# Decoder layer on one core: the attention loop rewritten as four rounds per step, with eight stages instead of seven and one shift transfer instead of four

## The chip, the cores and the metric

The kernel runs on one core of a Trainium2 chip. The metric is the device time in microseconds (us), the median of three runs. In rows, PE is TensorE's matmuls, PEld its weight loads, DVE is VectorE, ACT ScalarE, POOL GpSimd, and SP the engine that issues the transfers.

## The reference, cut to what matters

x is 16 sequences of 128 tokens with 256 features. Three layers follow each other: a recurrent mixer with ternary weights, cross attention, and a feed-forward network, each followed by a layer norm. The change touches the attention:

```
q = rope(x @ Wq)   -> 32 heads of 8      (one sequence: 128 x 256)
k, v = split(ctx @ Wkv)                  (128 keys)
k = rope(k)
w = softmax(q @ k.T / sqrt(8))           (32 heads of 128 x 128)
x = layernorm(x + (w @ v) @ Wout + bout)
```

## The kernel before, in words

A tile is one sequence (16 of them). Each engine has its own instruction stream, written out by hand; semaphores join them. `Pipeline` calls a step function with a list of tiles: stage `lag` works on tile s - lag at step s. The mixer has steps of its own over pairs of sequences (8 pairs, 6 stages). Its last steps are interleaved with the first attention steps (`BESIDE`), and the last four attention steps with the first feed-forward steps (`FEED`). Steps 8 to 15 of the attention are a hardware loop with four steps in its body; the others are unrolled.

What one tile goes through in attention:

- **context, keys_values, keys, queries.** PE transposes the context (L1024), multiplies it with Wkv (L1032, 2 matmul records of 512 columns), ACT copies the keys out (L844), POOL rotates them in four operations (L754 to L758 into `RK`), DVE casts them into `KA` (L919), POOL adds the low part (L785), and SP issues a DMA transpose to `kt` (L720). The queries take the same way without the product (L758, L930, L795, L730).
- **logits.** Heads are packed in four groups of 32 partitions. A chunk c (of four) is 8 heads: 8 matmuls of 32 rows (L1048) that use two of the four row groups, into one buffer of two PSUM banks, `ps_L`. DVE takes the row maxima of a chunk (L943), and only then may the next chunk be written.
- **maxima.** DVE negates (L952), PE transposes (L1059), DVE copies to `MT` (L961), and SP moves them with four transfers (L709, the tile is `region_t<-MT`) into the rows of QT that shift the logits.
- **logitsT.** Once these have landed, 8 matmuls a chunk (L1074) write the shifted, transposed logits into `ps_P`, two other banks. ACT takes their exponential into `PB` (L864), and only then may the next chunk be written.
- **values, sums, heads, output.** PE multiplies with the values (L1090, 16 records a chunk), ACT copies out (L873), PE transposes (L1103), DVE divides (L970, L979), PE transposes (L1114), ACT copies (L882), PE multiplies with Wout (L1124), DVE adds the residual (L988).
- **norm.** POOL scales the sums (L804, L805), ACT squares (L891), POOL makes the deviation (L814, L816), DVE normalizes (L997).

Logits and logitsT are separate calls in the before kernel, in different places of the PE stream. In the text, L(t, c) is chunk c of the logits of tile t, and LT the transposed one.

Of the kernel before, what the change touches and what calls it, by code (L numbers as in the profile page):

```python
# [25 lines left out]
ACT = mybir.ActivationFunctionType  # L26
# [587 lines left out]
def attention_layer(nc, ctx, res, ctx_in, B, S, D, H, HD):  # L614
# [8 lines left out]
    R = P // 4  # L623
# [4 lines left out]
    NB = 4  # L628

# [60 lines left out]
    def sync(sp):  # L690
        def step(ph, *ts):
# [40 lines left out]
            keys(2)  # L732
            shifts(3)
            context(0)
            queries(1)
        return step

    def gpsimd(pool):
# [21 lines left out]
        def step(ph, *ts):  # L760
# [56 lines left out]

            keys_low(1)
            means(5)
            queries(0)  # L820
            deviation(5)
            queries_low(0)
            keys(0)
        return step

    def scalar(act):
        def step(ph, *ts):
# [29 lines left out]
            def exp(lag, c):  # L857

                t = ts[lag]
                if t is None:  # L860
                    return
                act.wait_ge(LT_done, NCH * t + c + 1)
                wait(act, pv_done, NCH * t + c - 1)
                act.activation(PB[c % 2][:], ps_P, ACT.Exp, scale=exp_scale[:, 0:1]).then_inc(exp_done, 1)  # L864
# [28 lines left out]

            context(0)
            exp(3, 1)
            variance(5)
            exp(3, 2)
            keys(0)
            values(0)
            heads(4)  # L900
            exp(3, 3)
            sums(3)
            exp(2, 0)
        return step

    def vector(dve):
        dve.wait_ge(filled, 4)

        def step(ph, *ts):
# [44 lines left out]
            def maxima(lag):  # L954
# [5 lines left out]
                wait(dve, shift_in, 64 * t)  # L960
# [39 lines left out]
            normal(6)  # L1000
            reciprocal(4)
            rowmax(2, 3)
            negate(2)
            heads(4)
            maxima(2)
            queries(0)
            rowmax(1, 0)
            rowmax(1, 1)
            residual(4)
            keys(0)  # L1010
            rowmax(1, 2)
        return step

    def tensor(pe):
        def step(ph, *ts):
# [18 lines left out]
            def logits(lag, c):  # L1034

                t = ts[lag]
                if t is None:
                    return
                i = (ph - lag) % NB
                if c == 0:  # L1040
                    pe.wait_ge(QT_in[i % 2], landed(t, i % 2))
                    pe.wait_ge(KT_in[i % 2], landed(t, i % 2))
                wait(pe, max_done, NCH * t + c)
                n, j = slots(c)
                for k in range(4):
                    for b in range(2):
                        rows = slice(R * (j + b), R * (j + b) + R)
                        ins = pe.matmul(ps_L[:, b, k], QT[i][rows, n + k], KT[i][rows, n + k], start=True, stop=True,  # L1048
                                        tile_position=(R * (j + b), 0))
                ins.then_inc(L_done, 1)  # L1050
# [10 lines left out]
            def logitsT(lag, c):  # L1061

                t = ts[lag]
                if t is None:
                    return
                i = (ph - lag) % NB
                if c == 0:
                    pe.wait_ge(shift_in, 64 * t + 64)
                wait(pe, exp_done, NCH * t + c)
                n, j = slots(c)  # L1070
                for k in range(4):
                    for b in range(2):
                        rows = slice(R * (j + b), R * (j + b) + R)
                        ins = pe.matmul(ps_P[:, b, k], KT[i][rows, n + k], QT[i][rows, n + k], start=True, stop=True,  # L1074
                                        tile_position=(R * (j + b), 0))
                ins.then_inc(LT_done, 1)

            def values(lag, c):

                t = ts[lag]  # L1080
                if t is None:
                    return
                if c == 0:
                    pe.wait_ge(V_done, t + 1)
                    wait(pe, PO_done, t)
                pe.wait_ge(exp_done, NCH * t + c + 1)
                for e in range(2):
                    for g in range(4):
                        h = HC * c + 2 * g + e
                        ins = pe.matmul(ps_v[R * g:R * g + R, c], V[(ph - lag) % NB][:, h],  # L1090
                                        PB[c % 2][:, g // 2, 2 * (g % 2) + e],
# [34 lines left out]

            context(0)
            logits(2, 3)
            logitsT(3, 1)
            keys_values(0)  # L1130
            values(3, 0)
            logitsT(3, 2)
            maxima(2)
            heads(4)
            logits(1, 0)
            values(3, 1)
            logitsT(3, 3)
            values(3, 2)
            logits(1, 1)
            output(4)  # L1140
            values(3, 3)
            logits(1, 2)
            logitsT(2, 0)
            sums(3)
        return step

    def fill_values(pool, i):
# [6 lines left out]
                steps=Pipeline(B, 7, NB, 2), NCH=NCH, V_filled=V_filled, X2_done=X2_done, rq_done=rq_done, MT_done=MT_done, max_done=max_done,  # L1154
# [288 lines left out]
def decoder_layer(nc, x, ctx_in, pos, Wi, Wf, Wg, Wo, gnw, Wq, Wkv, Wout, bout, w_gate, w_up, w_down, out):  # L1443
# [6 lines left out]
    with ExitStack() as ctx:  # L1450
# [37 lines left out]
        BESIDE = 3  # L1488
# [7 lines left out]
        with nc.Block() as block:  # L1496
# [14 lines left out]
            def _(pool):  # L1511
# [19 lines left out]
                mixer["steps"].at(mix, M_END)  # L1531
                for k in range(BESIDE):
                    mixer["steps"].at(mix, M_END + 1 + k)
                    if k < 2:
# [203 lines left out]
```

## Time and profile before

| | us |
|---|---|
| median of 3 runs | 392.71 |
| lowest, highest | 390.38, 393.35 |
| span of the profiled execution (first to last instruction) | 388.1 |
| PE busy in it | 276.8 |
| DVE busy | 287.3 |
| ACT busy | 236.9 |
| POOL busy | 219.2 |

The profile has no time of its own for this execution beside its span; the span is 4.6 us below the median of the runs. Busy shares are means over stages that have different limits: the mixer (to about 118 us), the mixer's end beside the attention's first steps (to about 176 us), the steady attention (to about 272 us), its end (to about 315 us), and the feed-forward network. So each stage is read by itself.

### The profile page before, as it was taken

What the parts mean: (1) busy time and instruction counts of PE and PEld (TensorE: products, weight loads), DVE (VectorE), ACT (ScalarE), POOL (GpSimd) and SP (SyncE); (2) the same over time, 40 slices, a digit from 0 to 9 for tenths busy, and PEclk for the clock granted to TensorE, in tenths of its full rate; (3) what the DMA queues carried; (4) which work ended last, traced back from release to release, by engine and by line L of the source; (5) the groups of instructions that cost most, each with busy time, mean ns of one, the idle gap of its engine ahead of it and who ended that gap; (6) DMA issues with size and microseconds to landing.
All of it is one profiled execution on the core that took longest, in us unless ns stands there. A gap on an engine that the chain in (4) does not pass through costs nothing.

```text
span 388.1 us, 9850 instructions
## 1 busy us (share of the span) xinstructions
PE 276.8 (71%) x3140; PEld 176.7 (46%) x3140; DVE 287.3 (74%) x643; ACT 236.9 (61%) x485; POOL 219.2 (56%) x531
## 2 busy tenths in 40 slices
PE   0262652757757258688999999999897666989862
PEld 0131432535545135455566555555564333555441
DVE  4945899997894344477888888888754349999982
ACT  4349254515676033276777677777737428899993
POOL 5301255564687684566888877888501114576773
PEclk9986588869999657699999999999859669999998
DMA  7992000000000131345333435343300000010111
GB/s 198 329 294 47 0 3 0 0 1 0 0 3 0 27 63 28 63 51 77 64 64 65 64 71 83 70 85 66 58 2 3 0 2 0 14 43 27 41 42 54
DMA packets 53042, 20.38 MB, mean 53 GB/s; under 512 B 42256, under 2 KB 52240, under 8 KB 53008
## 3 DMA queue, kind: packets, MB, share of 16 engines
q1 hardware_dynamic: 53008, 19.95, 23.4%
q8 instruction: 18, 0.29, 0.3%
q14 instruction: 16, 0.13, 0.1%
HBM read 9.32 MB, written 2.10 MB: 29 GB/s over the span
## 4 chain that ended last, share of the span: by engine, by line
PE 26%; DVE 13%; POOL 11%; issue 10%; ACT 4%; DMA 2%; SPq 2%; DVEq 1%; POOLq 0%; ACTq 0%
PE psum L1090 7%; DVE M L943 5%; PE psum L1074 4%; PE psum L1048 4%; PE psum L1032 3%; PE psum L1392 3%; PE psum L1124 3%; ACT PB L864 2%; SPq L709 2%; DVE region_q L1367 2%; DMA region_t<-MT 1%; PE psum L1114 1%; DMA kt<-KA 1%; DVE fxabs L1417 1%; DVE KA L919 1%
## 5 line engine op out<-in xcount | busy, mean ns | idle before, releaser
L943 DVE TENSOR_REDUCE M<-psum 128x8 f32<-128x1024 f32 x64 | 77.6, 1213 | 24.4 <-PE psum L1048 24.1
L864 ACT ACTIVATE PB<-psum,exp_scale 128x1024 f32<-128x1024 f32 x64 | 71.6, 1118 | 23.2 <-PE psum L1074 23.1
L1090 PE MATMUL psum<-PB,region_g 128*32 128x128 f32 x1024 | 43.9, 292 | 0.3 <-ACT PB L864 0.3
L1392 PE MATMUL psum<-FW,FXT 128*128 128x512 f16 x128 | 31.2, 388 | 7.5 <-DVE FXT L1372 5.5
L1090 PEld LDWEIGHTS psum<-PB,region_g 128*32 128x32 f32 x1024 | 25.4, 113 | 20.3 <-issue 16.6
L1048 PE MATMUL psum<-kt,region_t 32*128 32x128 f16 x512 | 27.0, 227 | 9.8 <-DVE M L943 7.5
L1074 PE MATMUL psum<-region_t,kt 32*128 32x128 f16 x512 | 26.0, 221 | 4.2 <-ACT PB L864 2.8
L1048 PEld LDWEIGHTS psum<-kt,region_t 32*128 32x128 f16 x512 | 15.4, 97 | 24.2 <-DVE M L943 14.2
L873 ACT ACTIVATE PO<-psum 128x512 f32<-128x512 f32 x16 | 9.6, 597 | 24.8 <-PE psum L1090 24.8
L1335 ACT ACTIVATE region_q<-psum,gs 128x512 f32<-128x512 f32 x32 | 20.5, 681 | 6.2 <-PE psum L1392 6.1
L1367 DVE TENSOR_TENSOR region_q<-region_q,psum 128x512 f32<-128x512 f32 x32 | 20.8, 684 | 2.5 <-PE psum L1392 1.1
L1392 PEld LDWEIGHTS psum<-FW,FXT 128*128 128x128 f16 x128 | 11.6, 100 | 23.5 <-issue 6.8
L1074 PEld LDWEIGHTS psum<-region_t,kt 32*128 32x128 f16 x512 | 15.7, 95 | 13.0 <-ACT PB L864 7.4
L382 PE MATMUL psum<-ident,U 128*128 128x128 f16 x32 | 4.0, 262 | 24.6 <-DVE U L282 17.8
L1124 PE MATMUL psum<-WoutS,ATT 128*128 128x256 f32 x64 | 20.9, 456 | 0.5 <-ACT ATT L882 0.5
L1032 PE MATMUL psum<-WkvS,CT 128*128 128x512 f32 x32 | 19.0, 676 | 2.4 <-ACT CT L835 2.4
L1376 DVE TENSOR_REDUCE habs<-region_q 128x1024 f32 (+1 forms) x16 | 19.5, 1217 | 0.2
L1349 ACT ACTIVATE region_q<-region_q,hq 128x1024 f16<-128x1024 f32 x16 | 18.4, 1148 | 1.8 <-POOL hq L1316 1.7
L247 ACT ACTIVATE SH<-H 128x512 f32<-128x512 f32 x8 | 5.0, 630 | 22.6 <-DVE H L340 22.6
L373 PE MATMUL psum<-WqS,X1T 128*128 128x256 f32 x64 | 18.8, 446 | 0.0
L785 POOL TENSOR_TENSOR KA<-RK,KA 128x256 f16<-128x256 f32 x16 | 10.7, 671 | 12.1 <-DVE KA L919 12.1
L795 POOL TENSOR_TENSOR QA<-RQ,QA 128x256 f16<-128x256 f32 x16 | 10.8, 672 | 12.0 <-DVE QA L930 11.6
(211 smaller groups left out, 787.4 us busy)
## 6 DMA issues: line engine op xcount, KB each, us to landing
X<-in_x_dram SPq DMA_DIRECT2D x4, 512.0 KB, 6.5
out_dram<-X SPq DMA_DIRECT2D x16, 128.0 KB, 1.7
region_k<-in_L_ffn_w_gate_dram SPq DMA_DIRECT2D x1, 1024.0 KB, 11.3
region_k<-in_L_ffn_w_up_dram SPq DMA_DIRECT2D x1, 1024.0 KB, 9.9
region_k<-in_L_ffn_w_down_dram SPq DMA_DIRECT2D x1, 1024.0 KB, 11.0
CS<-in_ctx_dram SPq DMA_DIRECT2D x16, 64.0 KB, 1.9
region_t<-MT SPq DMA_DIRECT2D x64, 2.0 KB
region_w<-in_L_attn_Wi_dram SPq DMA_DIRECT2D x1, 256.0 KB, 3.8
```

The lines of the kernel that those rows point to most:

```text
L373: ins = pe.matmul(ps_y[:, k], X1T[:, k, j], WqS[:, j], start=(j == 0), stop=(j == DC - 1))
L864: act.activation(PB[c % 2][:], ps_P, ACT.Exp, scale=exp_scale[:, 0:1]).then_inc(exp_done, 1)
L943: dve.tensor_reduce(M[:, j:j + 2, n:n + 4], ps_L, AX.X, ALU.max).then_inc(max_done, 1)
L1032: pe.matmul(ps_kv, CT[:], WkvS[:], start=True, stop=True).then_inc(kv_done, 1)
L1048: ins = pe.matmul(ps_L[:, b, k], QT[i][rows, n + k], KT[i][rows, n + k], start=True, stop=True, tile_position=(R * (j + b), 0))
L1074: ins = pe.matmul(ps_P[:, b, k], KT[i][rows, n + k], QT[i][rows, n + k], start=True, stop=True, tile_position=(R * (j + b), 0))
L1090: ins = pe.matmul(ps_v[R * g:R * g + R, c], V[(ph - lag) % NB][:, h], PB[c % 2][:, g // 2, 2 * (g % 2) + e], start=(e == 0), stop=(e == 1) ...
L1124: ins = pe.matmul(ps_y, ATT[:, n], WoutS[:, n], start=(n == 0), stop=(n == DC - 1))
L1335: act.activation(SG[:, half(n)], ps_gate[n], ACT.Silu, scale=gs[:, n, col(t1_)]).then_inc(sg_done[n], 1)
L1367: dve.tensor_tensor(hh[:, half(n)], SG[:, half(n)], ps_up[n], ALU.mult).then_inc(hh_done[n], 1)
L1376: dve.tensor_reduce(habs[:, col(t1_)], hh, AX.X, ALU.max, apply_absolute_value=True).then_inc(habs_done, 1)
L1392: ins = pe.matmul(psx[n], XT[:, c], w[c][:, half(n)], start=(c == 0), stop=(c == DC - 1))
```

## The change

The order of the calls within a step is new on all engines. On PE a logits chunk c of one tile and a logitsT chunk r of the next older tile are one call, `both`: for each k two matmuls of the first and two of the second, on the other two row groups. The logitsT chunks go in the order 1, 0, 3, 2 so that their row groups are always the ones that the logits chunk leaves free. There are eight stages instead of seven: keys_values has lag 1 instead of 0, logits lag 2 and 3 instead of 1 and 2, logitsT lag 3 and 4 instead of 2 and 3. `MT` moves in one transfer to the four rows of QT. The first attention step stands after the mixer's step `M_END` instead of one later, so that the attention ends beside the same mixer slot.

```diff
+    ORDER = (1, 0, 3, 2)
...
-                for j in range(4):
-                    sp.dma_start(QT[i][R * j + 3 * HD:R * j + 3 * HD + 1, :, :],
-                                 MT[NT * j:NT * j + NT, :]).then_inc(shift_in, 16)
+                sp.dma_start(QT[i][3 * HD:3 * R + 3 * HD + 1:R, :, :], MT[:]).then_inc(shift_in, 16)
...
-            keys(2)
             shifts(3)
-            context(0)
             queries(1)
+            keys(1)
...
+            means(6)
+            keys(1)
+            queries_low(1)
             keys_low(1)
-            means(5)
             queries(0)
-            deviation(5)
-            queries_low(0)
-            keys(0)
+            deviation(6)
...
+            exp(4, 1)
+            keys(1)
+            exp(4, 2)
+            values(1)
+            exp(4, 3)
+            heads(5)
             context(0)
...
+            rowmax(3, 3)
+            negate(3)
+            residual(6)
+            queries(1)
+            maxima(3)
+            rowmax(2, 0)
+            reciprocal(5)
+            heads(5)
+            keys(1)
+            rowmax(2, 1)
+            normal(7)
+            rowmax(2, 2)
...
+            def both(lag, c, lagT, r):
...
+                if t is not None:
+                    if c == 0:
+                        pe.wait_ge(QT_in[i % 2], landed(t, i % 2))
+                        pe.wait_ge(KT_in[i % 2], landed(t, i % 2))
+                    wait(pe, max_done, NCH * t + c)
+                if tT is not None:
+                    if r == 0:
+                        pe.wait_ge(shift_in, 16 * tT + 16)
+                    wait(pe, exp_done, NCH * tT + r)
                 n, j = slots(c)
+                nT, jT = slots(ORDER[r])
                 for k in range(4):
+                    if t is not None:
+                        for b in range(2):
+                            rows = slice(R * (j + b), R * (j + b) + R)
+                            ins = pe.matmul(ps_L[:, b, k], QT[i][rows, n + k], KT[i][rows, n + k], start=True,
+                                            stop=True, tile_position=(R * (j + b), 0))
+                    if tT is not None:
+                        for b in range(2):
+                            rows = slice(R * (jT + b), R * (jT + b) + R)
+                            insT = pe.matmul(ps_P[:, b, k], KT[iT][rows, nT + k], QT[iT][rows, nT + k], start=True,
+                                             stop=True, tile_position=(R * (jT + b), 0))
...
+            both(3, 3, 4, 1)
+            values(4, 0)
+            keys_values(1)
+            both(2, 0, 4, 2)
+            maxima(3)
+            values(4, 1)
+            sums(5)
+            both(2, 1, 4, 3)
+            values(4, 2)
+            heads(5)
             context(0)
...
+            both(2, 2, 3, 0)
+            values(4, 3)
+            output(5)
```

PE, one steady step, before (psum<-kt,region_t is a chunk of logits, psum<-region_t,kt one of logitsT, 32x128 the values):

```order
L1048 MATMUL psum<-kt,region_t 128x128 x8
L1074 MATMUL psum<-region_t,kt 128x128 x8
L1032 MATMUL psum<-WkvS,CT 128x512
L1090 MATMUL psum<-PB,region_g 32x128 x8
L1074 MATMUL psum<-region_t,kt 128x128 x8
L1059 MATMUL psum<-ident,MN 32x128
L1114 MATMUL psum<-ident,AT 128x128 x2
L1048 MATMUL psum<-kt,region_t 128x128 x8
```

Chunks of logits and of logitsT stand here in blocks of eight, with the values, Wkv's product and others between them.

PE, the first round of a steady step and the call behind it, now:

```order
L1052 MATMUL psum<-kt,region_t 128x128 x2
L1057 MATMUL psum<-region_t,kt 128x128 x2
L1052 MATMUL psum<-kt,region_t 128x128 x2
L1057 MATMUL psum<-region_t,kt 128x128 x2
L1052 MATMUL psum<-kt,region_t 128x128 x2
L1057 MATMUL psum<-region_t,kt 128x128 x2
L1052 MATMUL psum<-kt,region_t 128x128 x2
L1057 MATMUL psum<-region_t,kt 128x128 x2
L1086 MATMUL psum<-PB,region_g 32x128 x8
L1031 MATMUL psum<-WkvS,CT 128x512
```

The two chunks alternate in pairs, and Wkv's product stands behind the first chunk of values instead of ahead of it.

DVE, one steady step, before (M is the row maxima, KA and QA the casts, MN and MT the maxima's way, AT the division, y2sum the residual, r2std the norm):

```order
L997 TENSOR_SCALAR X<-X,n2mean,r2std 128x256
L970 RECIPROCAL rs<-psum 128x32
L943 TENSOR_REDUCE M<-psum 128x2x4
L952 TENSOR_SCALAR MN<-M 128x32
L979 TENSOR_TENSOR AT<-psum,rs 128x256
L961 COPY MT<-psum 32x128
L930 CAST QA<-RQ 128x32x16
L943 TENSOR_REDUCE M<-psum 128x2x4 x2
L988 SCALAR_TENSOR_TENSOR X,y2sum<-psum,X 128x256
L919 CAST KA<-RK 128x64x8
L943 TENSOR_REDUCE M<-psum 128x2x4
```

The keys' cast has three row maxima of the step ahead of it.

DVE, one steady step, now:

```order
L951 TENSOR_SCALAR MN<-M 128x32
L987 SCALAR_TENSOR_TENSOR X,y2sum<-psum,X 128x256
L929 CAST QA<-RQ 128x32x16
L960 COPY MT<-psum 32x128
L942 TENSOR_REDUCE M<-psum 128x2x4
L969 RECIPROCAL rs<-psum 128x32
L978 TENSOR_TENSOR AT<-psum,rs 128x256
L918 CAST KA<-RK 128x64x8
L942 TENSOR_REDUCE M<-psum 128x2x4
L996 TENSOR_SCALAR X<-X,n2mean,r2std 128x256
```

The cast of the keys (KA) now stands ahead of the second row maxima of a step instead of ahead of the last, and two of the four are no longer side by side.

POOL, a steady step, now (rkA to RK rotate the keys, rqA to RQ the queries of the next tile):

```order
L803 TENSOR_TENSOR n2mean<-y2sum,mean_factor 128x1
L804 TENSOR_TENSOR n2mean_r<-y2sum,mean_r_factor 128x1
L753 TENSOR_TENSOR rkA<-KS,kcos 128x256
L754 TENSOR_TENSOR rkB<-KS,ksin 128x128
L755 TENSOR_TENSOR rkB<-KS,ksin 128x128
L757 TENSOR_TENSOR RK<-rkA,rkB 128x256
L794 TENSOR_TENSOR QA<-RQ,QA 128x32x8
L784 TENSOR_TENSOR KA<-RK,KA 128x32x8
```

The keys' rotation stands right behind the scaling of the residual's sums; before, the queries' rotation, the deviation and the queries' low part stood between them.

## Rows read from the trace of the kernel before

**Rows 1.** Stretches: length, busy us of each engine, granted clock, DMA share, GB/s.
```profile
176.50:271.70 95.20, 90.83 (x1564) 56.16 (x1566) 81.77 (x142) 69.93 (x121) 77.35 (x154) 1.00 0.40 71
...
110.00:120.00 10.00, 6.14 (x46) 4.92 (x45) 9.23 (x27) 7.28 (x21) 7.15 (x19) 1.00 0.00 1
...
280.00:289.00 9.00, 8.33 (x96) 5.25 (x95) 3.65 (x5) 2.88 (x5) 0.63 (x3) 0.50 0.02 3
```

**Rows 2.** Timeline of PE, steady step: start, us, line, shapes [idle before].
```profile
252.12 1.13 PE L1032 MATMUL psum<-WkvS,CT 128*128 128x512 f32 x2
253.18 0.65 PE L1090 MATMUL psum<-PB,region_g 128*32 128x128 f32 x16
253.75 0.40 PE L1074 MATMUL psum<-region_t,kt 32*128 32x128 f16 x8
254.08 0.23 PE L1059 MATMUL psum<-ident,MN 128*32 128x128 f16 x1
...
256.74 1.13 PE L1124 MATMUL psum<-WoutS,ATT 128*128 128x256 f32 x4
...
260.09 0.40 PE L1048 MATMUL psum<-kt,region_t 32*128 32x128 f16 x8 [0.17 <-DVE M L943]
...
260.64 1.13 PE L1032 MATMUL psum<-WkvS,CT 128*128 128x512 f32 x2
```

**Rows 3.** Timeline of PE: 16 full-array matmuls of the same width.
```profile
150.03 1.06 PE L1227 MATMUL psum<-ident,region_w 128*128 128x128 f16 x16
```

**Rows 4.** Timeline of DVE in the steady step.
```profile
251.97 0.35 DVE L970 RECIPROCAL rs<-psum 128x32 f32<-128x32 f32 x1
252.24 1.16 DVE L943 TENSOR_REDUCE M<-psum 128x8 f32<-128x1024 f32 x1
253.43 0.31 DVE L952 TENSOR_SCALAR MN<-M 128x32 f16<-128x32 f32 x1
253.66 0.41 DVE L979 TENSOR_TENSOR AT<-psum,rs 128x256 f32<-128x256 f32 x1
254.44 0.21 DVE L961 COPY MT<-psum 32x128 f16<-32x128 f16 x1 [0.37 <-PE psum L1059]
...
255.04 1.23 DVE L943 TENSOR_REDUCE M<-psum 128x8 f32<-128x1024 f32 x1
...
258.04 0.42 DVE L988 SCALAR_TENSOR_TENSOR X<-psum,X 128x256 f32 x1
...
258.39 0.42 DVE L919 CAST KA<-RK 128x512 f16<-128x512 f32 x1
```

**Rows 5.** Timeline of ACT (one row) and POOL in the steady step.
```profile
255.20 0.38 ACT L844 ACTIVATE KS<-psum 128x256 f32<-128x256 f32 x1
...
255.75 0.62 POOL L754 TENSOR_TENSOR rkA<-KS,kcos 128x256 f32<-128x256 f32 x1
...
257.39 0.73 POOL L758 TENSOR_TENSOR RK<-rkA,rkB 128x256 f32<-128x256 f32 x1
...
259.52 0.19 POOL L804 TENSOR_TENSOR n2mean<-y2sum,mean_factor 128x1 f32 x1
```

**Rows 6.** Timeline of POOL and PE, the attention's first steps beside the mixer's last.
```profile
118.26 0.20 POOL L167 TENSOR_TENSOR t<-yvar,eps 128x2 f32<-128x2 f32 x1 [1.85 <-ACT junk L226]
...
139.32 2.07 PE L1032 MATMUL psum<-WkvS,CT 128*128 128x512 f32 x2 [1.13 <-ACT CT L835]
141.72 0.61 PE L1048 MATMUL psum<-kt,region_t 32*128 32x128 f16 x8 [0.33 <-DMA kt<-KA]
...
176.49 0.40 PE L1048 MATMUL psum<-kt,region_t 32*128 32x128 f16 x8 [0.71 <-issue]
```

**Rows 7.** Timeline: SP's four shift transfers, and PE's wait at the attention's end.
```profile
263.20 2.72 SPq L709 DMA_DIRECT2D region_t<-MT  x4
...
296.08 0.40 PE L1074 MATMUL psum<-region_t,kt 32*128 32x128 f16 x8 [0.42 <-DMA region_t<-MT]
```

**Rows 8.** The chain that ended last: start, us, what.
```profile
294.31 1.72 DMA region_t<-MT
```

More of the change, by code:

```diff
@@ L861, in exp @@
                     return
-                act.wait_ge(LT_done, NCH * t + c + 1)
-                wait(act, pv_done, NCH * t + c - 1)
-                act.activation(PB[c % 2][:], ps_P, ACT.Exp, scale=exp_scale[:, 0:1]).then_inc(exp_done, 1)
+                act.wait_ge(LT_done, NCH * t + r + 1)
+                wait(act, pv_done, NCH * t + r - 1)
+                act.activation(PB[r % 2][:], ps_P, ACT.Exp, scale=exp_scale[:, 0:1]).then_inc(exp_done, 1)
             def sums(lag):
@@ L892, in variance @@
                                accum_out=yvar[:, col(t)]).then_inc(var_done, 1)
-            context(0)
[L895 to L903, printed above, removed]
+            exp(4, 1)
[4 more added lines that the diff above has]
+            heads(5)
+            context(0)
+            variance(6)
+            exp(3, 0)
+            sums(4)
         return step
@@ L959, in maxima @@
                 dve.wait_ge(mT_done, t + 1)
-                wait(dve, shift_in, 64 * t)
+                wait(dve, shift_in, 16 * t)
                 dve.tensor_copy(MT[:], ps_m).then_inc(MT_done, 1)
@@ L1032, in keys_values @@
                 pe.matmul(ps_kv, CT[:], WkvS[:], start=True, stop=True).then_inc(kv_done, 1)
[L1034 to L1043, printed above, removed]
+            def both(lag, c, lagT, r):
+                t, tT = ts[lag], ts[lagT]
+                i, iT = (ph - lag) % NB, (ph - lagT) % NB
+                if t is not None:
[7 more added lines that the diff above has]
+                    wait(pe, exp_done, NCH * tT + r)
@@ L1052, in maxima @@
+                if t is not None:
+                    ins.then_inc(L_done, 1)
+                if tT is not None:
+                    insT.then_inc(LT_done, 1)
             def maxima(lag):
@@ L1059, in maxima, with values @@
                 pe.transpose(ps_m, MN[:].rearrange("p j t -> p (j t)"), ident16[:]).then_inc(mT_done, 1)
-            def logitsT(lag, c):
+            def values(lag, r):
                 t = ts[lag]
@@ L1065, in logitsT @@
                     return
[L1066 to L1083, printed above, removed]
+                c = ORDER[r]
+                if r == 0:
                     pe.wait_ge(V_done, t + 1)
                     wait(pe, PO_done, t)
-                pe.wait_ge(exp_done, NCH * t + c + 1)
+                pe.wait_ge(exp_done, NCH * t + r + 1)
                 for e in range(2):
@@ L1625, in _ @@
                 mixer["steps"].loop(dve, mix)
-                mixer["steps"].at(mix, M_END)
                 att = attn["vector"](dve)
                 for k in range(BESIDE):
-                    mixer["steps"].at(mix, M_END + 1 + k)
-                    ffw["first_bank"](dve, k)
+                    mixer["steps"].at(mix, M_END + k)
+                    if k > 0:
+                        ffw["first_bank"](dve, k - 1)
                     attn["steps"].at(att, k)
+                mixer["steps"].at(mix, M_END + BESIDE)
                 dve.wait_ge(mixer["x1_done"], NG)
@@ L1665, in _ @@
                 mixer["steps"].loop(pe, mix)
-                mixer["steps"].at(mix, M_END)
                 att = attn["tensor"](pe)
                 banks = mixer["banks_read"]
-                pe.wait_ge(banks["i"], NG)
-                pe.wait_ge(banks["g"], NG)
                 for k in range(BESIDE):
-                    mixer["steps"].at(mix, M_END + 1 + k)
-                    ffw["transposes"](pe, k)
+                    mixer["steps"].at(mix, M_END + k)
                     if k == 0:
                         pe.wait_ge(banks["ni"], NG)
+                    if k == 1:
+                        pe.wait_ge(banks["i"], NG)
+                        pe.wait_ge(banks["g"], NG)
                         pe.wait_ge(tables["v_in"], 8 * 16)
-                    if k == 1:
+                    if k > 0:
+                        ffw["transposes"](pe, k - 1)
+                    if k == 2:
                         pe.wait_ge(banks["f"], NG)
@@ L1684, in _ @@
                     attn["steps"].at(att, k)
-                mixer["steps"].at(mix, M_END + 1 + BESIDE)
+                mixer["steps"].at(mix, M_END + BESIDE)
                 pe.wait_ge(banks["h"], NG)
```

74 lines of the change are left out of this document (21 added, 53 removed).

## The prediction

> **What bounds the kernel now.** I read the stretches first, then one steady attention step engine by engine, then the attention's two ends. In the steady stretch PE is busy 90.83 of 95.20 us at clock 1.00, and DVE 81.77 [rows 1]. A step lasts 8.52 us (from 252.12 to 260.64), and in it PE stands still only for short waits such as the 0.17 us before a logits chunk [rows 2]. So PE's own sum bounds this stretch, with DVE close behind. What the reader is to see: the change can take PE work away, but DVE, POOL and the waits between them decide what is left of it. At the attention's end, from 280 to 289, the granted clock is 0.50, the lower of its two levels (1.2 GHz) [rows 1].
>
> **PE's part.** A chunk of 8 matmuls takes 0.33 us of PE until the next kind of matmul starts (253.75 to 254.08), two chunks behind each other 0.55 (260.09 to 260.64) [rows 2]. Within a chunk the last matmul starts about 0.40 - 0.21 = 0.19 us after the first, 27 ns apart, while full-array matmuls of the same width are (1.06 - 0.21)/15 = 56 ns apart [rows 3]: two row groups work at once. If four do, `both` costs what one chunk costs now, 0.33; if not, 0.55. I take 0.33. Per step that is 4 x 0.33 = 1.32 against 4 x 0.33 + 2 x 0.55 = 2.42 now, so PE's sum falls by 1.1 us, to some 7.1.
>
> **A steady step of the new kernel, round by round.** Time 0 is the start of its first `both`. PE: values from 0.33 (0.58 long, 253.18 to 253.75), Wkv from 0.91, its results at 0.91 + 1.13 = 2.04 [rows 2]. ACT copies the keys (0.38), done at 2.46. POOL rotates them in 2.37 (255.75 to 257.39 + 0.73) [rows 5]. But POOL has the scaling of the residual's sums in front, and waits there for DVE: row maxima from 0.44 (0.40 of `both`, and 0.04), negation at 0.44 + 1.19, residual 0.23 later, done with its accumulator at 2.3 [rows 4]; two scalings of 0.19 [rows 5] put the rotation at 2.65. Both ways end at RK = 5.04. DVE comes to the keys' cast earlier: 2.82 for the second row maxima (1.63 + 0.23 + 0.35 + 0.60 for the queries' cast and MT, 254.44 to 255.04), then 1.19 + 0.27 + 0.33 for the division gives 4.61 [rows 4]. It waits 0.43. Cast 0.42 and row maxima 1.23 end at 6.73; the fourth `both` starts at 6.78; PE then has 0.33 + 0.58 + 1.06 for the output, which is as long as Wkv's [rows 2], and starts the next step at 8.75. The last row maxima end before that: they can start at 7.23, when DVE has done the norm and `both` its work, and end at 8.46. ACT fits: its exponentials start at 0.44, 2.45, 4.56 and 7.23, each done before the `both` that needs its buffer.
>
> So the step is 8.75 us, where PE's sum alone would be 7.1. PE's gain becomes waiting: 0.6 us before the third `both` and 1.3 before the fourth. The keys' chain, which before ended with slack because their cast came two row maxima later, is the new bound. From tile 3 to tile 14 (11 steps) that is 96.3 us against 95.2 measured [rows 1]: **+1.1**.
>
> **Beside the mixer.** The queries' rotation of tile 0 moves ahead of POOL's mixer work at 118.26, where POOL waited 1.85 us [rows 6]. It takes 2.37 [rows 5], so the mixer's work starts about 0.5 later. The keys' low part and the next queries' rotation, 3 us of POOL, now stand ahead of the mixer's following step, so that step starts on POOL about 0.7 later. Yet its casts on DVE come some 3 us earlier, since DVE no longer waits for POOL to do the queries first, and the step's X and its transposes end 1.2 to 1.4 earlier. Wkv then doesn't wait 1.13 for the context's copy, which was made a step before, and tile 0's logits don't wait 0.33 for their keys [rows 6]. Sum for their first chunk: 1.3 + 1.1 + 0.3 = 2.7. The wait for the context's copy goes in the next two steps too (three such waits in all, 1.1 to 1.2 each), and 0.7 us of waiting before tile 3 (176.49) becomes about 0.2 [rows 6]. Together **-5.6** at tile 3. Bounds: 0, if POOL's later mixer work eats it, and -8, with every named wait gone (1.85 + 3 x 1.13 + 0.33 + 0.71 = 6.3) and DVE's earlier start kept in full.
>
> **The shift transfer.** Four issues take 2.72 us of SP; one should take a quarter, 0.68 [rows 7]. In steady steps the transfer has slack: MT at 3.0, landed at about 3.0 + 0.7 + 1.7 [rows 8] = 5.4, needed at 6.78; it costs nothing. If one issue with rows in four places took as long as four, it lands at 3.0 + 2.7 + 1.7 = 7.4, and the step is 0.6 longer; at best nothing is gained. I take nothing. At the end of the attention tile 15's transfer is on the chain: LT waited 0.42 for it after other work [rows 7], and its chunk now has nothing in front. I count 2.0 less for the issues, of which 0.6 is lost to the row maxima's place: **-1.4**.
>
> **The extra stage** adds a step but starts one mixer slot earlier, so tile by tile the slots are the same; its residual comes one step later than its output, but at the end the norm stands in the same slot as before. Cost 0, covered by the feed-forward's first steps.
>
> **The clock.** From 280 to 289, at 0.50, PE is busy 8.33 of 9.00 us and gets through 96 matmuls; the steady stretch does 1564 in 95.2, 148 in nine [rows 1]. So such a spell loses 9 x (1 - 96/148) = 3.2 us where PE bounds, a little less where it had slack: **3**. New: in every step PE is busy only about 1.8 of the 3.7 us between the second round's end and the fourth round. I expect one such spell more than now, in the steady stretch: **+3**.
>
> **Sum:** +1.1 - 5.6 - 1.4 + 3 = -2.9 on the profiled execution's span of 388.1, so 385.2. The runs' median stands 4.6 above this span; I keep the distance: 392.7 - 2.9 = 389.8 us. Within its own terms this case spans 387 to 392.5.
>
> A rule of the Trainium skill speaks against the side by side: "TensorE: Matmul & The Clock Gate", Part 1, says that from one matmul's start to the next there are never less than about 25 ns however small they are. The 27 ns above agree with it as well as with pairs of 56 ns. By this rule `both` would take 16 x 27 ns and the switch, 0.55, which is the third rival below.
>
> **Rivals.**
> - **The clock stays up** (0.20). For it: from 110 to 120 us PE was busy 6.14 of 10 us at clock 1.00, less than the 7.1 of 8.75 expected here [rows 1]. Then the spell's +3 is absent: 386.8.
> - **The keys' cast isn't late** (0.10), if POOL or the key copy is 0.4 us quicker than I add up; then DVE goes on at 4.61, the step is 8.32, and PE has no long pause: 386.8 - 11 x 0.43 = 382.1. Against it: both ways into POOL give the same 5.04.
> - **Four matmuls don't run at once** (0.13). `both` is 0.55, and two of them lie on the bounding ring (first and fourth): 0.44 a step, 4.8 in 11 steps: 394.6.
> - **Slower: the clock falls again and again** (0.17). Place: PE's pause before the fourth round, in every one of some 12 steps. Price 3 us a spell; from four spells on the kernel is more than 1% slower: 386.8 + 4 x 3 = 398.8. For it: the clock did fall at the end of the steady stretch, when PE began to wait more; against: the steady stretch kept 1.00 throughout, the wait of 0.71 before tile 3 within it or at its edge [rows 1, 6].
> - **The start brings nothing** (0.05): POOL's mixer work, 0.5 to 0.7 later, holds back the rest: 389.8 + 5.6 = 395.4. The change then does to PE what it says, and the time stays.
>
> **Numbers.** My forecast has 0.35. Range 382.5 to 398: it leaves out about 1 in 10 on each side. A measurement of this kernel tells 1% (3.9 us) from no change, its three runs being 3.0 apart. Faster by over 1% (under 388.8): 0.10 of the forecast's case, the first two rivals and a part of others, 0.40. Within 1%: 0.25 of the forecast, 0.10 of the third rival, 0.05 of the last, 0.40. Slower: 0.20.
>
> **What would show it.** Right: steps of 8.6 to 8.9 us; DVE's KA cast idle before it for POOL's RK, 0.3 to 0.5; PE's idle time before the logits up to above 1.5 us a step, released by DVE M; the 16 matmuls of `both` starting within 0.25; tile 0's first logits near 139 and tile 3's near 171; one more stretch with a clock of 0.5 between 175 and 275. Wrong: steps of 8.3 or under, or `both` at 0.5 and more; KA without a wait; no earlier start at tile 3. The weakest terms are the start's -5.6 and the number of slow spells.

## The result and the profile after

The changed kernel takes 412.34 us (median of 4 runs, 409.5 to 414.64) against 391.54 (4 runs, 386.94 to 393.35) before: a ratio of 1.06, 95% interval 1.0525 to 1.0675. It is 21 us slower; I had predicted 389.8, with 382.5 to 398 as the range. The profiled execution takes 414.64 us and spans 412.9. In what follows the ratios compare undisturbed executions of both kernels on one chip, while the medians take in all of them, so a ratio need not be the quotient of two medians.

Where the 24.8 us between the two profiled spans lie, by the start of L(3, 0), the first chunk of tile 3's logits, and of L(15, 0):

| | before | after | difference |
|---|---|---|---|
| start to L(3, 0) | 176.49 | 177.61 | +1.1 |
| L(3, 0) to L(15, 0), 12 steps | 104.43 | 130.69 | +26.3 |
| L(15, 0) to the end | 107.15 | 104.62 | -2.5 |

All of the loss is in the steady steps: 10.89 us each instead of 8.70. Stretches of the kernel after, columns as in [rows 1]; the first answers to the steady row there, the second is the 12 steps, and the last four lie in one piece of it:

```profile
176.50:271.70 95.20, 74.98 (x1243) 43.57 (x1242) 67.01 (x110) 56.55 (x96) 60.20 (x120) 0.82 0.34 56
...
177.61:308.30 130.69, 103.03 (x1703) 60.48 (x1703) 91.86 (x152) 77.65 (x129) 79.56 (x160) 0.81 0.33 55
...
236.40:239.80 3.40, 3.40 (x44) 2.12 (x36) 1.22 (x1) 1.60 (x2) 2.08 (x5) 0.50 0.75 136
239.80:246.70 6.90, 4.82 (x102) 2.64 (x90) 6.16 (x11) 4.92 (x9) 4.17 (x9) 0.99 0.02 4
246.70:253.50 6.80, 6.47 (x70) 3.60 (x70) 3.79 (x8) 2.72 (x3) 2.79 (x7) 0.50 0.43 86
253.50:260.30 6.80, 4.37 (x106) 2.66 (x105) 5.00 (x9) 4.21 (x9) 5.39 (x11) 1.00 0.21 39
```

Before, the steady stretch had clock 1.00, 1564 matmuls and PE busy for 90.83 us [rows 1]. Now it gets through 1243 in the same time, with PE idle for 20 us and a mean clock of 0.82. The last four rows show that this mean is a change between the two levels: the clock falls to 0.50, comes back, and falls again, 11 times between L(3, 0) and L(15, 0), in nearly every step.

PE in one such step. Of the matmuls of `both` the first and last rows of the second round are shown, and the first row of the other rounds (L1052 is the logits' half, L1057 the transposed one; otherwise as [rows 2]):

```profile
239.45 0.28 PE L1052 MATMUL psum<-kt,region_t 32*128 32x128 f16 x2
...
239.95 0.65 PE L1086 MATMUL psum<-PB,region_g 128*32 128x128 f32 x16
...
241.58 0.23 PE L1052 MATMUL psum<-kt,region_t 32*128 32x128 f16 x2
241.59 0.23 PE L1057 MATMUL psum<-region_t,kt 32*128 32x128 f16 x2
...
241.76 0.22 PE L1052 MATMUL psum<-kt,region_t 32*128 32x128 f16 x2
241.76 0.22 PE L1057 MATMUL psum<-region_t,kt 32*128 32x128 f16 x2
241.91 0.23 PE L1071 MATMUL psum<-ident,MN 128*32 128x128 f16 x1
...
243.74 0.23 PE L1052 MATMUL psum<-kt,region_t 32*128 32x128 f16 x2 [0.57 <-DVE M L942]
...
244.92 0.27 PE L1023 MATMUL psum<-ident,CS 128*128 128x128 f32 x1
247.03 0.29 PE L1052 MATMUL psum<-kt,region_t 32*128 32x128 f16 x2 [1.84 <-DVE M L942]
...
247.58 1.08 PE L1086 MATMUL psum<-PB,region_g 128*32 128x128 f32 x16
248.59 2.08 PE L1120 MATMUL psum<-WoutS,ATT 128*128 128x256 f32 x4
250.60 0.28 PE L1052 MATMUL psum<-kt,region_t 32*128 32x128 f16 x2
```

Three things are to be seen. At full clock `both` takes 241.91 - 241.58 = 0.33 us: the four row groups do work at once. PE then waits 0.57 and 1.84 for the row maxima. And behind the long wait everything runs at half clock: the values take 1.01 until the output starts, where before they took 0.57 until the next matmuls, the output 2.01, where Wkv's product of the same length took 1.06 [rows 2]. The step lasts 11.15.

DVE and POOL at that wait (three rows of DVE, two of POOL):

```profile
243.98 0.42 DVE L978 TENSOR_TENSOR AT<-psum,rs 128x256 f32<-128x256 f32 x1
244.78 0.88 DVE L918 CAST KA<-RK 128x512 f16<-128x512 f32 x1 [0.38 <-POOL RK L757]
245.58 1.21 DVE L942 TENSOR_REDUCE M<-psum 128x8 f32<-128x1024 f32 x1
...
244.01 0.73 POOL L757 TENSOR_TENSOR RK<-rkA,rkB 128x256 f32<-128x256 f32 x1
244.70 0.67 POOL L794 TENSOR_TENSOR QA<-RQ,QA 128x256 f16<-128x256 f32 x1
```

The keys' cast waits 0.38 for the rotation, as forecast, and then takes 0.88 where it took 0.42 before [rows 4]. On the page of the kernel after all 16 casts are like that, mean 874 ns:

```profile
L918 DVE CAST KA<-RK 128x512 f16<-128x512 f32 x16 | 14.0, 874 | 12.0 <-POOL RK L757 11.9
```

While it runs, POOL adds the queries' low part (L794); before, nothing ran on POOL during this cast.

The rotation itself could start once POOL had scaled the residual's sums, and in this step POOL waited for the residual, which follows the first row maxima on DVE:

```profile
242.09 0.19 POOL L803 TENSOR_TENSOR n2mean<-y2sum,mean_factor 128x1 f32 x1 [3.36 <-DVE X L987]
```

The key copy on ACT ends at 242.06 here. In the next step, where Wkv's product runs at half clock, the rotation waits 1.0 for the key copy instead.

### The profile page after: what moved, and what is told of

It reads as the page before. It is cut to its first block, busy times and chain, and to the rows that moved or that the text cites. A ratio compares the mean times of both kernels' runs of the same rounds, so it can differ in the third digit from the quotient of the medians.

```text
span 412.9 us, 9827 instructions
## 1 busy us (share of the span) xinstructions
PE 280.6 (68%) x3140; PEld 175.0 (42%) x3140; DVE 293.9 (71%) x643; ACT 237.8 (58%) x485; POOL 216.3 (52%) x531
## 3 DMA queue, kind: packets, MB, share of 16 engines
HBM read 9.32 MB, written 2.10 MB: 28 GB/s over the span
## 4 chain that ended last, share of the span: by engine, by line
PE 23%; DVE 16%; POOL 13%; issue 13%; ACT 4%; DMA 1%; DVEq 1%; POOLq 1%; ACTq 0%
DVE M L942 7%; PE psum L1120 6%; PE psum L1086 4%; PE psum L1052 3%; POOL RK L757 3%; PE psum L1384 3%; PE psum L373 2%; DVE KA L918 2%; POOL rkB L754 2%; POOL rkB L755 2%; PE psum L1031 2%; DVE region_q L1359 2%; ACT PB L863 1%; POOL rkA L753 1%; DMA kt<-KA 1%
## 5 line engine op out<-in xcount | busy, mean ns | idle before, releaser
L1052 PE MATMUL psum<-kt,region_t 32*128 32x128 f16 x512 | 29.2, 241 | 41.8 <-DVE M L942 39.1
L1086 PE MATMUL psum<-PB,region_g 128*32 128x128 f32 x1024 | 48.4, 314 | 0.3 <-ACT PB L863 0.3
L1052 PEld LDWEIGHTS psum<-kt,region_t 32*128 32x128 f16 x512 | 17.0, 102 | 71.8 <-issue 34.1
L803 POOL TENSOR_TENSOR n2mean<-y2sum,mean_factor 128x1 f32<-128x1 f32 (+1 forms) x16 | 3.4, 212 | 55.1 <-DVE X L987 55.1
L1086 PEld LDWEIGHTS psum<-PB,region_g 128*32 128x32 f32 x1024 | 27.8, 121 | 7.4 <-issue 3.1
L1057 PE MATMUL psum<-region_t,kt 32*128 32x128 f16 x512 | 29.0, 240 | 1.7 <-ACT PB L863 1.7
L1120 PE MATMUL psum<-WoutS,ATT 128*128 128x256 f32 x64 | 28.8, 597 | 0.5 <-ACT ATT L881 0.5
L918 DVE CAST KA<-RK 128x512 f16<-128x512 f32 x16 | 14.0, 874 | 12.0 <-POOL RK L757 11.9
L1031 PE MATMUL psum<-WkvS,CT 128*128 128x512 f32 x32 | 21.2, 750 | 0.0
L753 POOL TENSOR_TENSOR rkA<-KS,kcos 128x256 f32<-128x256 f32 x16 | 9.9, 617 | 19.8 <-issue 17.2
L1120 PEld LDWEIGHTS psum<-WoutS,ATT 128*128 128x128 f32 x64 | 16.6, 286 | 7.7 <-issue 4.5
```

What stands on the lines that cost most here:

```text
L918: dve.tensor_copy(ka[:, :, 0:3:2], RK[:].rearrange("p (h d) -> p h d", d=HD).unsqueeze(2) .broadcast_to([P, H, 2, HD])).then_inc(k1_done, 1)
L1031: pe.matmul(ps_kv, CT[:], WkvS[:], start=True, stop=True).then_inc(kv_done, 1)
L1057: insT = pe.matmul(ps_P[:, b, k], KT[iT][rows, nT + k], QT[iT][rows, nT + k], start=True, stop=True, tile_position=(R * (jT + b), 0))
L1120: ins = pe.matmul(ps_y, ATT[:, n], WoutS[:, n], start=(n == 0), stop=(n == DC - 1))
```

## The experiments

**Theory:** two things beyond my sum lengthen the step: the cast is slowed by POOL beside it, and PE's pause lets the clock fall in every step. Both hang on a ring: first round, then Wkv and key copy or row maxima, residual and POOL's scalings (whichever ends last), rotation, cast, row maxima, last round, first round. **Rivals:** the side by side itself is slow; the single transfer is; the clock is a by-product of something else.

**1. Keep PE busy in the pauses.** Filler matmuls into unused columns of the maxima's bank, three ahead of the third round and eight ahead of the fourth:

```diff
+            def filler(n):
+                if ts[2] is None or ts[5] is None:
+                    return
+                pe.wait_ge(MT_done, ts[3] + 1)
+                for _ in range(n):
+                    pe.matmul(psum[:, 4, P:4 * P], ident16[:], ident16[:].unsqueeze(1).broadcast_to([P, 3, P]),
+                              start=True, stop=True)
...
+            filler(3)
             both(2, 1, 4, 3)
...
+            filler(8)
             both(2, 2, 3, 0)
```

> The changed kernel with 11 more matmuls (16-bit, 384 columns, the identity times itself, into unused columns of the maxima's bank) in each step where all stages run: 3 behind the sums, 8 behind the context, where TensorE waits 0.57 and 1.84 us for the row maxima in the step looked at. They compute nothing that is used. Theory of the clock: the pauses bring the clock to 0.5 in every step, so that the fourth round's values and output take 1.0 and 2.0 us; with the pauses filled the clock stays at 1.0, a step falls from 11.1 to about 9.3 us and 12 steps give 20 us back: about 392. Rival, the ring alone (the keys' chain, row maxima and waits make the 11 us, the clock is a by-product of TensorE's waiting): 1.8 us more TensorE work in each step, 412 or up to 10 more.

Measured: 394.37 us, 1.0078 of before (1.0019 to 1.0137). Work that computes nothing makes the kernel 18 us faster. The 12 steps and one of them (columns as above), then PE in that step:

```profile
172.95:284.73 111.78, 103.92 (x1834) 61.93 (x1834) 91.92 (x152) 77.58 (x129) 79.28 (x160) 1.00 0.34 65
...
228.40:237.80 9.40, 8.79 (x154) 5.19 (x153) 7.83 (x14) 6.52 (x11) 6.86 (x14) 1.00 0.33 65
```
```profile
232.00 1.46 PE L1070 MATMUL psum<-ident 128*128 128x384 f16 x8
234.00 0.23 PE L1052 MATMUL psum<-kt,region_t 32*128 32x128 f16 x2 [0.53 <-DVE M L942]
234.33 0.64 PE L1095 MATMUL psum<-PB,region_g 128*32 128x128 f32 x16
234.91 1.13 PE L1129 MATMUL psum<-WoutS,ATT 128*128 128x256 f32 x4
```

The clock stays at 1.00 over all 12 steps, which take 111.8 us instead of 130.7. PE waits for the same row maxima, but the output behind the wait takes 1.13 instead of 2.08. So 18.9 of the 26.3 us lost in the steps are the clock. 111.8 against 104.4 before, 7.4 us, is what the ring costs by itself.

**2. Take POOL away from the cast.** The keys' low part ahead of the queries' on POOL, and their transfers in that order on SP:

```diff
-            queries_low(1)
             keys_low(1)
+            queries_low(1)
...
             shifts(3)
-            queries(1)
             keys(1)
+            queries(1)
```

> The changed kernel with GpSimd's keys_low ahead of queries_low, and the keys' DMA transpose ahead of the queries'. The cast of the keys on VectorE takes 0.87 us in the changed kernel and 0.42 in the one before; in the changed one GpSimd starts the queries' low part at the same moment. Theory that the two engines hold each other up: the cast takes 0.42 again and, lying on the bounding ring, a step is 0.4 us shorter: 4 to 6 us less in all, about 407, unless the queries' transpose, now later by about 1.3 us, is waited for at the second round (then no change). Rival (the cast is slow for another reason, its place in the loop or its operands): 0.87 as before, and no change or 1 us per step more, since GpSimd now waits for the cast.

Measured: 398.39 us, 1.0274 (1.0196 to 1.0353). The cast, in a steady step on DVE:

```profile
229.12 0.43 DVE L918 CAST KA<-RK 128x512 f16<-128x512 f32 x1
```

It is back at its old duration in all 16 tiles. The gain, 14 us, is over twice what I expected of it, since the shorter pause also spares slow stretches: the clock falls 4 times in the 12 steps instead of 11. But the queries' transfer now lands late (PE waits 5.2 us for `region_t<-QA` in the steady stretch), so this order isn't the best one.

**3. Both edits.**

> Both edits together: the filler matmuls and the swap on GpSimd. Theory of the clock plus theory of the cast: about 9.3 - 0.4 = 8.9 us a step, 387 to 389 in all, faster than the kernel before. Rival, the ring alone: as the swap alone or slower.

Measured: 394.75 us, as run 1 and not the 387 to 389 expected. The steps shrink only to 9.20 us from 9.32, because the queries' transfer takes the cast's place (3.9 us of waiting for it), and this run reached L(3, 0) 4.5 us later than run 1, which I can't explain.

**4. The chunks of `both` behind each other** instead of in turn:

```diff
-                for k in range(4):
-                    if t is not None:
+                if t is not None:
+                    for k in range(4):
                         for b in range(2):
...
-                    if tT is not None:
+                if tT is not None:
+                    for k in range(4):
                         for b in range(2):
```

> The changed kernel with the eight matmuls of the logits and the eight of the transposed logits of a round behind each other instead of in alternating pairs; nothing else. If four row groups work at once only when the pairs alternate, a round takes 0.23 us more of TensorE at full clock, and two rounds of four lie on the bounding ring: 0.45 a step, 5 us in all, about 417; the rounds' logits start at the same time but their transposed chunk ends later. If the alternation brings nothing (the order of issue does not matter): no change, 412.

Measured: 412.39 us, the same as the change (the ratio, 1.0379, 1.0293 to 1.0465, is against other executions of before). The clock falls 11 times here too. Run 10 shows why nothing changes.

**5. The keys' cast one row maxima later.** A single line on DVE:

```diff
             heads(5)
-            keys(1)
             rowmax(2, 1)
+            keys(1)
             normal(7)
```

> The changed kernel with VectorE's cast of the keys one row maxima later (behind the third round's instead of ahead of it), where the kernel before has it in about this place. Theory of the ring: the step is bound by the chain from Wkv's product over the keys' rotation and the cast to the row maxima; taken out of it, TensorE's pause before the fourth round falls from 1.8 us to under 1, the clock falls seldom, and a step is 8.4 to 8.8 us instead of 11.1: 380 to 388 in all. Rival, the clock alone: TensorE has 1 us less work a step than before and must wait somewhere, so the clock keeps falling in most steps and the time stays above 400.

Measured: 386.93 us, 0.9862 of before (0.9766 to 0.9959), 25 us less than the change. The 12 steps, then DVE and PE in one:

```profile
174.46:279.81 105.35, 84.66 (x1701) 50.72 (x1702) 85.71 (x153) 77.12 (x128) 78.72 (x160) 0.98 0.38 69
```
```profile
221.17 1.22 DVE L942 TENSOR_REDUCE M<-psum 128x8 f32<-128x1024 f32 x1
222.30 0.42 DVE L918 CAST KA<-RK 128x512 f16<-128x512 f32 x1
```
```profile
220.59 0.23 PE L1052 MATMUL psum<-kt,region_t 32*128 32x128 f16 x2 [0.58 <-DVE M L942]
...
222.63 0.23 PE L1052 MATMUL psum<-kt,region_t 32*128 32x128 f16 x2 [0.59 <-DVE M L942]
...
227.31 0.23 PE L1052 MATMUL psum<-kt,region_t 32*128 32x128 f16 x2 [0.68 <-DMA kt<-KA]
```

The row maxima that the next round needs no longer stand behind the cast. The cast doesn't wait and takes 0.42, since POOL has finished the queries' part. PE's longest pause before a round is 0.68 in this step instead of 1.84. Over the 12 steps its waits for row maxima stay at 0.73 or less; one wait for the keys' transfer reaches 1.49, and the clock stays up behind it. The clock falls once, at 175.4, right behind L(3, 0). A step takes 8.78 us. PE is busy for 84.66 us in the 12 steps; before, the same 12 steps (176.49 to 280.92) had 98.31. So the change does take 1.14 us a step off PE, and the time stays nearly what it was, because a ring and not PE bounds the step.

**6. Late cast and filler.**

> The late cast and the 11 filler matmuls together. If the ring is gone by the late cast alone, the fillers bring little (the same as the late cast within 1%), or cost up to 5 us where they now stand in TensorE's way. If the clock still falls with the late cast, they give the rest: 380 to 386.

Measured: 388.71 us, 0.9967 (0.9901 to 1.0033): not better than run 5. With the ring relaxed there is nothing for the filler to save.

**7. The change with four shift transfers** as before.

```diff
-                sp.dma_start(QT[i][3 * HD:3 * R + 3 * HD + 1:R, :, :], MT[:]).then_inc(shift_in, 16)
+                for j in range(4):
+                    sp.dma_start(QT[i][R * j + 3 * HD:R * j + 3 * HD + 1, :, :],
+                                 MT[NT * j:NT * j + NT, :]).then_inc(shift_in, 16)
...
```

The two waits on `shift_in` count to 64 for each tile again instead of 16.

> The changed kernel with four shift transfers instead of one. My reckoning: the transfer has 1.3 us or more of slack in a steady step, more so in steps of 11 us, and is on the chain at the end of the attention only: 1.4 to 2 us more, 412 to 415. Rival (one transfer of four rows takes longer to land than four): up to 0.6 us less per step.

Measured: 416.95 us, 1.0672 (1.058 to 1.0764), so 4.6 more than the change. PE's waits at the attention's end, which the change doesn't have:

```profile
309.55 0.29 PE L1054 MATMUL psum<-kt,region_t 32*128 32x128 f16 x2 [1.37 <-DMA region_t<-MT]
...
319.31 0.40 PE L1059 MATMUL psum<-region_t,kt 32*128 32x128 f16 x8 [1.69 <-DMA region_t<-MT]
```

From L(15, 0) to the end it takes 109.7 us, the change 104.6. The steady steps are nearly the same with one transfer or four (10.77 and 10.89 us). The single transfer is worth its price at the end, and there alone.

**8 and 12. The kernel before with one transfer,** the same edit the other way round.

> The kernel before with one shift transfer instead of four, nothing else. Its steady step is bound by TensorE, and the transfer is waited for 0.42 us at the end of the attention: 0 to 2 us less, which its run-to-run spread (385.9 to 402.2) may hide. Rival (one transfer lands later than four): slower by more than 2.

> The kernel before with one shift transfer in place of four, as in e8_before_one, in more rounds, on the same chip as the run beside it. Theory that the new order of the rounds has nothing of its own left: this kernel is as fast as the best form of the change, a ratio of 0.985 to 0.993. If the order is worth something beside the transfer: 0.993 to 1.0 here.

Measured: 0.9849 (0.9715 to 0.9983), from 2 executions that the ratio takes in, and 1.0043 (1.0017 to 1.007), from 8 on another chip. The two don't agree; the second rests on more. In its trace L(15, 0) to the end takes 103.9 us against 107.2, yet that didn't show in the ratio. How much the transfer brings in the old order stays open between 2.9% less and 0.7% more, the ends of the two intervals.

**9. Late cast, and the first chunk's row maxima ahead of the MT copy.**

```diff
-            maxima(3)
             rowmax(2, 0)
+            maxima(3)
             reciprocal(5)
```

> The change with the keys' cast one row maxima later (as in e5_late), and on DVE the row maxima of the next tile's first chunk ahead of the copy of the maxima into MT instead of behind it. Ring theory: the late cast left a ring of 8.88 us (218.42 to 227.31 in the trace of e5_late), through both, PE's transpose of the maxima, the MT copy, row maxima, division, row maxima, the keys' cast, POOL's low part and the transposing transfer. The row maxima can then start at 218.86 instead of 219.30, so the ring loses 0.4 us a step: steps of 8.4 to 8.6 us, 12 of them, 4 to 5 us less than e5_late's 386.9, so 381 to 384 us and a ratio to before of 0.965 to 0.98. Rival, PE or the row maxima bound the step once the cast is late: steps stay at 8.8, time within 1% of e5_late. Slower rival: MT comes 0.8 later and its transfer holds back the fourth round; PE then waits for region_t<-MT and steps are over 9.

Measured: 385.89 us, 0.9909 (0.9865 to 0.9953). Eight of the 12 steps take 8.3 to 8.5 us, as the ring says. The others take 8.9, 10.3, 9.7 and 9.2 us, and the last three of these end with waits for the keys' transfer of 2.37, 1.85 and 1.45 us. The longest:

```profile
226.37 0.23 PE L1052 MATMUL psum<-kt,region_t 32*128 32x128 f16 x2 [2.37 <-DMA kt<-KA]
```

This transfer landed 5.1 us after its issue; the median of the five between 200 and 245 us was 3.2. The clock stayed up behind this wait, and fell at 269.7, at the end of the one of 1.85. Runs 3, 6, 8 and 12 have a step of about 10 us near this time too, also with a wait for a transfer of keys or queries; where the delay comes from stays open. The version is faster than the kernel before, by 0.5 to 1.4%, and not told apart from run 5. The time expected, 381 to 384 us, was missed by 2 us.

**10. Late cast, chunks behind each other.**

> The change with the late cast, and the two chunks of both issued one behind the other instead of alternating. In e4_apart this made no difference, but there the step had over 2 us of PE idle time. If the alternation of row groups is worth something once the ring is shorter, each both takes 0.55 instead of 0.33 us: one of them (the round before the transpose of the maxima) lies on the ring, 0.2 a step, 2 to 3 us in all, so 389 to 390 us. If PE has slack all round: the same as e5_late within 1%.

Measured: 386.64 us, 0.9934 (0.9882 to 0.9986), as run 5. PE at one round:

```profile
219.04 0.23 PE L1052 MATMUL psum<-kt,region_t 32*128 32x128 f16 x2 [0.71 <-DVE M L942]
219.07 0.23 PE L1058 MATMUL psum<-region_t,kt 32*128 32x128 f16 x2
219.10 0.23 PE L1052 MATMUL psum<-kt,region_t 32*128 32x128 f16 x2
219.14 0.22 PE L1058 MATMUL psum<-region_t,kt 32*128 32x128 f16 x2
```

The eight L1052 are issued first, and still L1058's start between them: PE takes work for free row groups ahead of its turn. `both` takes 219.40 - 219.04 = 0.36. So the order of the calls is not what puts the chunks side by side; their row groups are.

**11. Late cast, both chunks on the same row groups.**

```diff
-    ORDER = (1, 0, 3, 2)
+    ORDER = (0, 1, 2, 3)
```

> The change with the late cast, and the transposed chunks in the order 0, 1, 2, 3, so that the two chunks of each both stand on the same two row groups. In e4_apart and e10_late_apart the two chunks, though issued one behind the other, still started in turn in the trace, since they were on different row groups. If the row groups are what makes both short, both takes 0.55 us here instead of 0.33 to 0.36; one of the four lies on the ring of e5_late (ahead of the transpose of the maxima) and a part of the others ahead of the row maxima: 0.2 to 0.5 a step, 3 to 6 us more than e5_late, a ratio to before of 0.995 to 1.01. If the side by side is worth nothing at all in time: the ratio of e5_late, 0.986 to 0.993.

Measured: 393.52 us, 1.0177 (1.0092 to 1.0261): some 3% above run 5 by the ratios. PE at the round ahead of the transpose:

```profile
236.28 0.23 PE L1052 MATMUL psum<-kt,region_t 32*128 32x128 f16 x2 [0.40 <-issue]
236.83 0.23 PE L1071 MATMUL psum<-ident,MN 128*32 128x128 f16 x1
```

`both` takes 0.55. Nine of the 12 steps take 8.8 to 9.5 us. Three are longer: 12.2 us with the clock at 0.50 up to 187.5, 10.5 us with a fall in it, and 10.3 us, which ends with a wait of 1.44 for the keys' transfer. By the medians it is 6.6 us above run 5, by the ratios 12; my 3 to 6 us counted the ring alone.

## Why the prediction was wrong

Point by point, by its steps:

- **PE's part** held. `both` is 0.33, and PE's sum fell by 1.14 us a step (run 5), where 1.1 was forecast. The third rival, `both` at 0.55, is what run 11 built: its price was 4.8 us, and run 11 lies 6.6 us above run 5 by the medians.
- **The steady step's chain** held up to the cast. RK came 5.29 us after the first `both` (244.01 + 0.73 - 239.45; 5.04 forecast, 0.17 of the difference from a `both` at half clock), and the wait was 0.38 against 0.43. One reading in the sum was off: it says that both ways into POOL give the same 5.04, and by its own terms they give 2.46 + 2.37 = 4.83 through the key copy and 2.65 + 2.37 = 5.02 through the residual. In the step shown the residual's way did end last.
- **The term "Cast 0.42"** failed. I took its duration from a row where POOL did nothing beside it, and the new order puts the queries' low part there. It took 0.88. On the ring that is 0.45 a step, about 5.4 of the 7.4 us that run 1's steps lie above those of before; my +1.1 had no place for it. The order of POOL that I showed ahead of the prediction had the rows RK, QA low, KA low: all that was missing was to ask what runs during the cast. The Trainium skill, "SBUF — State Buffer", section "SBUF: two separate sides", has a rule for this: VectorE and GpSimd share a pair of ports, and of certain VectorE operations and a GpSimd one the one that "starts first gets the pair for the whole instruction". By the trace, POOL's addition started at 244.70 and the cast at 244.78, ending 0.29 after POOL did. That agrees in the order of the two, though 0.29 is less than the 0.42 that the cast takes alone. The queries' cast beside a 128x1 operation of POOL stays at 0.42, so not every POOL operation costs it.
- **The clock, +3**, is the step that failed most. I expected one spell in the steady stretch, and gave the case of a fall in every step 0.17. I had named the place (the pause before the fourth round), the mechanism and the sign, but judged the likelihood by a mixer stretch with PE busy 6.14 of 10 us [rows 1]. A mean busy share over ten microseconds hides a pause; the pause itself, 0.6 and 1.3 us by my own sum, had no equal in the steady stretch before, whose waits for row maxima were 0.3 or less. And the pause came out at 1.84 behind the slow cast. That rival's sum was too small, because it had only four spells, and its price for a spell was too large: 11 cost 18.9 us, 1.7 each rather than 3. The price of 3 was read from a stretch of 9 us at 0.50; here a mean clock of 0.81 over 130.69 us makes about 50 us at 0.50, some 4.5 for each fall. Per microsecond at half clock the price is the same within the reading: 18.9 / 50 = 0.38 against 3.2 / 9 = 0.36. Its 398.8 would have been 386.8 + 18.9 = 405.7 with all 11 at this price.
- **Two errors fed each other.** Run 2 removed the cast's 0.45 a step and gained 14 us, not 5: a longer pause means more slow stretches, and matmuls at half clock lie on the same ring.
- **Beside the mixer, -5.6** was not seen: +1.1 in this trace. This is partly the execution: here the clock fell during the mixer at 116.96, which it did not do in runs 1, 4 and 7. These have the same order of work up to L(3, 0) but for the chunks of run 4 and the transfers of run 7, and there it stands at 172.95, 175.55 and 175.60, against 176.49: -3.5, -0.9 and -0.9. With the later cast it is -2.0 (run 5) and -3.1 (run 9). So most traces show a gain, smaller than forecast, and they spread by as much as the gain itself. In the change's first attention steps POOL's rotation waits for the keys of each step, and the cast waits behind it on DVE for 5.3, 1.4, 0.7 and 1.1 us in the first four. So the keys' chain probably bounds these steps too; no run tested it. I had counted the removed waits and not this new one.
- **The shift transfer, -1.4**: right in place and sign, too small. The end is 2.5 us shorter than before, and going back to four transfers costs 4.6 us.
- **The extra stage** at 0 is neither borne out nor refuted. The end is 2.5 us shorter than before, but with four transfers (run 7) it is 109.7 us, 2.5 longer than before: the new order may cost something there that the single transfer hides.
- **From span to median.** I kept 4.6 us between them; the profiled executions lie 1.7 us above their spans (414.64 against 412.9), so the rest was scatter between runs. That is small here.

With the right durations, the ring gives 8.75 + 0.45 = 9.2 us (9.32 with the clock held, run 1), and the fall in each step adds 1.6.

What stays open: where the delay of 2 us in one step's keys transfer comes from, what the new order costs at the attention's end, and what the single transfer is worth in the old order.

## What to carry to other kernels

When two engines' operations are moved so that they newly run side by side, take neither duration from a row where they ran alone; look for each operation of the ring at what the new order puts beside it. When a change shortens PE's work but leaves a ring through other engines, the freed time appears as pauses, and a pause of 1 to 2 us in each step, as here, can cost more than the work removed; try at once whether useless matmuls in the pause make the kernel faster, since that settles it in one run. Moving one cast behind the row maxima that others wait for turned 6% slower into some 1% faster.

## What the hardware showed that I had not expected

- A DVE cast of 128x512 elements from f32 to f16 takes 0.42 us alone and 0.88 when POOL's addition of two SBUF operands (0.67) has started 0.08 us before it. POOL's addition keeps its 0.67.
- 16 matmuls of 32 rows in four row groups start within 0.19 us, 12 ns apart on average, where two row groups gave 27 ns (from [rows 2], in the prediction); at half clock `both` takes 0.50. The Trainium skill, "TensorE: Matmul & The Clock Gate", Part 3, says that PE pulls the weight loads of other row groups ahead of matmuls in flight, so that their matmuls overlap; run 10's rows agree in the overlap. They go further: there matmuls too start ahead of ones that were issued before them (L1058 at 219.07, ahead of most of L1052). The rule of Part 1 that stood beside my forecast, of at least about 25 ns from start to start, doesn't hold across row groups here, by the 12 ns.
- The granted clock fell 11 times in 12 steps that each had a pause of 1.2 to 1.9 us before the fourth round, once in 12 steps whose waits for row maxima were 0.73 or less (run 5), and never where filler stood in the pauses (run 1). A single long pause was not always followed by a fall: not the one of 1.49 in run 5, nor that of 2.37 in run 9.
